# Moving two thirds of a hidden-state product from the sort stage to the gather stage of a graph layer

### What is the reference?

```python
h = relu(layernorm(x))
edge_in = concat([h[src], h[dst], edge_attr])           # (50000, 576)
msg = relu(edge_in @ W1.T + b1) @ W2.T + b2
agg = segment_sum(msg, src)                             # (3125, 256)
xr, xz, xn = split(agg @ W_ih.T + b_ih)                 # 3 x (3125, 256)
hr, hz, hn = split(h @ W_hh.T + b_hh)
r, z = sigmoid(xr + hr), sigmoid(xz + hz)
n = tanh(xn + r * hn)
out = x + (1 - z) * n + z * h
```

### What does the change do?

- Of the products of h with W_hh only the last 256 columns (`gn`) stay in the sort stage. The transposed h is stored to a table in DRAM, four blocks of it are loaded back ahead, and the first 512 columns are computed as 50 pieces of 256 columns (`hidden`): eight before the first tile of the gather stage, the other 42 after every ninth tile. They are evicted by ScalarE and stored from there.
- Four PSUM banks instead of two take the sorted superchunks, and six pick buffers instead of four let VectorE be three superchunks ahead. For the pieces, the transposes of the gather stage have one bank instead of two.
- The layer norm's statistics are computed in two batches: six blocks in the first chunk, the others in chunks 1 to 4.
- In the setup, TensorE does the folded weights between the counts, not ahead of them.
- The update stage's first gate loads are issued before the gather stage ends; buffers move accordingly.

```diff
+HB = 4
+PR = 3
+STAT_C = (1, 3, 4, 6, 7)
+STAT_A = 6
...
+        nh_tmp = room[:, 2560:2560 + 4 * H].rearrange("p (r n) -> p r n", r=2)
+        hT = room[:, 3584:3584 + 2 * H].rearrange("p (r c n) -> p r c n", r=2, c=2)
...
+        hT_in = room[:, 0:HB * H].rearrange("p (r c n) -> p r c n", r=HB, c=2)
+        g_out = room[:, 2560:2560 + 4 * H].rearrange("p (r n) -> p r n", r=2)
...
-        picks = cut(4160, 4, GR * LN, of=arena_r)
+        picks = cut(4160, 2 * PR, GR * LN, of=arena_r)
...
+        ps_sort = bank[2:6]
+        ps_tr, ps_pre, ps_seg = bank[0], bank[2:6], bank[6:8]
...
-                return [(nodes[0], 0, 1, 2, 3), (nodes[1], 4, 5, 6, 7)]
-            where = (2, 3, 5, 6) if kc == 1 else (0, 1, 4, 5) if kc + 1 < NCH else (0, 1, 2, 3)
+                return [(nodes[0], 0, 1, 2), (nodes[1], 4, 5, 6)]
+            where = (2, 3, 5) if kc == 1 else (0, 1, 4) if kc + 1 < NCH else (0, 1, 2)
             return [(b, *where) for b in nodes]
+
+
+
+        PIECES = 2 * NB
+        EARLY = 2 * HB
+
+        def ps_gh(q):
+            return bank[1 + q % 2 if q < EARLY else 1][:, 0:H]
+
+        def piece_tile(q):
+            return 4 + 9 * (q - EARLY)
...
             def store_nodes(b):
+                sp.wait_ge(hT_ready, b + 1)
+                sp.dma_start(hT_table[:, b, :], hT[:, b % 2, :, :].rearrange("p c n -> p (c n)")
+                             ).then_inc(hT_stored[b % 2], 16)
                 sp.wait_ge(q_ready, b + 1)
                 sp.dma_start(q_v[:, b, :], q_tmp[:, :]).then_inc(q_stored, 16)
-                sp.wait_ge(gh_ready, 2 * b + 2)
                 sp.wait_ge(h_ready, b + 1)
-                sp.dma_start(spill_v[:, b, :], g_tmp[:, b % 2, :]).then_inc(g_stored[b % 2], 16)
+                sp.wait_ge(gn_ready, b + 1)
+                sp.dma_start(spill_v[:, b, 2 * H:GW], nh_tmp[:, b % 2, :]).then_inc(nh_stored[b % 2], 16)
...
+            def load_hT(b):
+                if b >= HB:
+                    sp.wait_ge(gh_psum, 2 * (b - HB + 1))
+                sp.dma_start(hT_in[:, b % HB, :, :].rearrange("p c n -> p (c n)"), hT_table[:, b, :]
+                             ).then_inc(hT_loaded[b % HB], 16)
+
+            def store_gates(b):
+                sp.wait_ge(gh_ready, 2 * b + 2)
+                sp.dma_start(spill_v[:, b, 0:2 * H], g_out[:, b % 2, :]).then_inc(g_stored[b % 2], 16)
...
+                for b in range(HB, NB):
+                    if t - SR < piece_tile(2 * b + 1) + 4 <= t - SR + GRP:
+                        if b == UB:
+                            for r in range(2):
+                                sp.wait_ge(g_stored[r], 16 * (UB // 2))
+                            for r in range(3, UB):
+                                load_gates(r, r)
+                        store_gates(b)
+                        if b + HB < NB:
+                            load_hT(b + HB)
...
+            sp.wait_ge(gh_psum, PIECES)
+            for r in range(2):
+                sp.wait_ge(g_stored[r], 16 * len(range(r, NB, 2)))
+            for r in range(3):
+                load_gates(r, r)
...
-                if s >= 2:
-                    dve.wait_ge(sorted_psum, s - 1)
+                if s >= PR:
+                    dve.wait_ge(sorted_psum, s - PR + 1)
                 for i, t in enumerate(tiles_of(s)):
-                    V.tensor_scalar(picks[:, (2 * s + i) % 4, :], lane_code[:, :], code[:, kc % 2, t % CH:t % CH + 1],
+                    V.tensor_scalar(picks[:, (2 * s + i) % (2 * PR), :], lane_code[:, :], code[:, kc % 2, t % CH:t % CH + 1],
...
-                    if s >= 2:
-                        pick(s)
+                    if s + PR - 1 < SC:
+                        pick(s + PR - 1)
                     if kc == 0:
                         if c == 0:
                             biases()
-                        if 1 <= c <= 5:
-                            moments(range(5 * (c - 1), 5 * c))
-                        if c == 5:
-                            variances()
+                        if 1 <= c <= STAT_A:
+                            moments([c - 1])
+                        if c == STAT_A:
+                            variances(batch_a)
                     if kc == 1 and c == 0:
-                        norms()
+                        norms(0, batch_a)
                         weights()
+                    if 1 <= kc <= 4 and c in STAT_C:
+                        i = STAT_A + (kc - 1) * len(STAT_C) + STAT_C.index(c)
+                        if i < NB:
+                            moments([i])
+                    if kc == 4 and c == 7:
+                        variances(batch_b)
+                    if kc == 5 and c == 1:
+                        norms(1, batch_b)
...
-            def move_gh(b, part):
-                lo, n = ((0, 512), (512, 256))[part]
-                act.wait_ge(gh_psum, 2 * b + part + 1)
-                A.activation(g_tmp[:, b % 2, lo:lo + n], bank[2 + part][:, 0:n], ACT.Copy).then_inc(gh_ready, 1)
+            def move_gn(b):
+                act.wait_ge(gn_psum, b + 1)
+                A.activation(nh_tmp[:, b % 2, 0:H], bank[0][:, 2 * P:2 * P + H], ACT.Copy).then_inc(gn_ready, 1)
+
+            def move_gh(q):
+                b, part = q // 2, q % 2
+                act.wait_ge(gh_psum, q + 1)
+                if part == 0:
+                    if b < 2:
+                        act.wait_ge(nh_stored[b], 16 * len(range(b, NB, 2)))
+                    else:
+                        act.wait_ge(g_stored[b % 2], 16 * (b // 2))
+                A.activation(g_out[:, b % 2, part * H:(part + 1) * H], ps_gh(q), ACT.Copy).then_inc(gh_ready, 1)
...
-                A.activation(tT[:, t % 4, :], ps_tr[t % 2][:, 0:2 * P], ACT.Copy).then_inc(tT_ready, 1)
+                A.activation(tT[:, t % 4, :], ps_tr[:, 0:2 * P], ACT.Copy).then_inc(tT_ready, 1)
...
+            for q in range(EARLY):
+                move_gh(q)
...
+                for q in range(EARLY, PIECES):
+                    if t == piece_tile(q) + 1:
+                        move_gh(q)
...
+            def count(g):
+                pe.wait_ge(bins_made, g + 1)
+                for k in range(g * 7, g * 7 + 7):
+                    for i in range(2):
+                        t = 2 * J * k + i * J
+                        last = T.matmul(bank[7][:, k:k + 1], in_bin[:, t:t + J, :].rearrange("p t b -> p (t b)"),
+                                        ones_b[:, 0:1], start=(i == 0), stop=(i == 1))
+                if g == 6:
+                    last.then_inc(counted, 1)
+
+            def fold_weights(k):
+                for lo, n, one in ((0, 512, bank[1 + 2 * k]), (512, 256, bank[2 + 2 * k])):
                     for c in range(2):
                         last = T.matmul(one[:, 0:n], w2_s[:, c, k * P:(k + 1) * P], wih_s[:, c, lo:lo + n],
                                         start=(c == 0), stop=(c == 1))
                 last.then_inc(wc_psum, 1)
-            for lo, n, one in ((0, 512, bank[5]), (512, 256, bank[0])):
-                for c in range(2):
-                    last = T.matmul(one[:, 0:n], b2_s[:, c:c + 1].to_broadcast([P, P]), wih_s[:, c, lo:lo + n],
-                                    start=(c == 0), stop=(c == 1))
-            last.then_inc(wc_psum, 1)
+
+            def fold_bias():
+                pe.wait_ge(b2_in, 32)
+                pe.wait_ge(wc_ready, 1)
+                for lo, n, one in ((0, 512, bank[0]), (512, 256, bank[1])):
+                    for c in range(2):
+                        last = T.matmul(one[:, 0:n], b2_s[:, c:c + 1].to_broadcast([P, P]), wih_s[:, c, lo:lo + n],
+                                        start=(c == 0), stop=(c == 1))
+                last.then_inc(wc_psum, 1)
 
             pe.wait_ge(iota_ready, 1)
-            for k in range(KN):
-                if k % 7 == 0:
-                    pe.wait_ge(bins_made, k // 7 + 1)
-                for i in range(2):
-                    t = 2 * J * k + i * J
-                    last = T.matmul(bank[7][:, k:k + 1], in_bin[:, t:t + J, :].rearrange("p t b -> p (t b)"),
-                                    ones_b[:, 0:1], start=(i == 0), stop=(i == 1))
-            last.then_inc(counted, 1)
+            for g in range(7):
+                count(g)
+                if g == 1:
+                    pe.wait_ge(wc_in, 32)
+                    fold_weights(0)
+                if g == 3:
+                    fold_weights(1)
+            fold_bias()
...
-                if s >= 2:
-                    pe.wait_ge(sorted_moved, s - 1)
+                if s >= 4:
+                    pe.wait_ge(sorted_moved, s - 3)
                 for g in range(GR):
                     for i, t in enumerate(tiles_of(s)):
-                        last = T.matmul(bank[4 + s % 2][0:LN, g * ROW:(g + 1) * ROW],
-                                        picks[:, (2 * s + i) % 4, g * LN:(g + 1) * LN], rows[:, kc % 2, t % CH, :],
```

(145 more changed lines are left out.)

30 lines of the change are left out of this document (11 added, 19 removed).

### What did one profiled run look like?

One profiled execution on the slowest core, in us unless ns is written; L12 is line 12 of the kernel. 1 busy time (PEld: TensorE's weight loads), 2 busy tenths in 40 slices (PEclk: granted clock), 3 DMA queues, 4 the chain that ended last, 5 costly groups with the idle time before them and its releaser, 6 DMA issues.

```text
span 1008.0 us, 21302 instructions
## 1 busy us (share of the span) xinstructions
PE 906.0 (90%) x5539; PEld 697.2 (69%) x5562; DVE 721.8 (72%) x2218; ACT 510.4 (51%) x1314; POOL 683.2 (68%) x719
## 2 busy tenths in 40 slices
PE   5689999999999986999899989999989999988995
PEld 3466666656666656888787878888878887874553
DVE  7866666646666635877777777777777777766998
ACT  1145555555555543655555555555555555543543
POOL 7446666655666656777777777777777777762877
PEclk9569999999999997999999999999999999998998
DMA  9636666656666558655555555555556555474883
GB/s 300 195 109 203 193 197 205 206 176 198 194 207 195 162 172 243 195 160 158 160 160 160 159 158 159 159 159 160 160 158 162 159 159 159 136 90 128 239 229 115
DMA packets 118668, 176.24 MB, mean 175 GB/s; under 512 B 15184, under 2 KB 88208, under 8 KB 118560
## 3 DMA queue, kind: packets, MB, share of 16 engines
q0 software_dynamic: 33216, 90.48, 31.0%
q1 hardware_dynamic: 80848, 79.98, 28.3%
q10 hardware_dynamic: 4496, 4.47, 1.4%
HBM read 117.62 MB, written 57.23 MB: 173 GB/s over the span
## 4 chain that ended last, share of the span: by engine, by line
PE 29%; DVE 20%; DMA 18%; POOL 14%; issue 13%; ACT 4%; DVEq 2%; ACTq 0%; SPq 0%; POOLq 0%
DMA arena<-q_table,didx 16%; POOL arena L459 14%; PE bank L1064 10%; PE bank L1091 6%; DVE arena_r L603 3%; DVE arena L747 3%; DVE arena_r L611 2%; DVE xs L756 2%; DVE arena L804 2%; PE bank L1155 2%; ACT arena_r L844 2%; PE bank L1092 2%; PE bank L1083 2%; DVE arena L797 1%; DVEq L756 1%
## 5 line engine op out<-in xcount | busy, mean ns | idle before, releaser
L459 POOL DMA_INDIRECT arena<-q_table,didx x416 | 394.8, 949 | 130.3 <-issue 107.6
L445 POOL DMA_INDIRECT sorted_rows<-arena,dest_i x196 | 199.7, 1019 | 138.9 <-ACT arena L851 99.2
L919 ACT ACTIVATE arena<-arena 128x256 f32<-128x256 f32 x416 | 173.8, 418 | 235.3 <-DVE arena L747 235.3
L1155 PE MATMUL bank<-arena,arena_r 128*128 128x257 f32 x832 | 256.2, 390 | 40.5 <-ACT arena L919 36.6
L747 DVE TENSOR_TENSOR arena<-bank,arena 128x256 f32<-128x256 f32 x416 | 174.7, 420 | 116.9 <-DMA arena<-q_table,didx 101.1
L603 DVE TENSOR_SCALAR arena_r<-lane_code,code 128x336 fp32r<-128x336 f32 x392 | 136.3, 394 | 80.7 <-PE bank L1064 80.5
L756 DVE TENSOR_TENSOR xs<-xs,bank 128x257 f32 x416 | 173.6, 417 | 10.0 <-issue 3.3
L1138 PE MATMUL bank<-ident_r,arena_r 128*128 128x128 f32 x416 | 166.9, 401 | 12.3 <-DVE arena_r L741 12.3
L1064 PE MATMUL bank<-arena_r 128*112 128x130 f32 x1176 | 157.7, 276 | 17.6 <-DVE arena_r L603 15.7
L1155 PEld LDWEIGHTS bank<-arena,arena_r 128*128 128x128 f32 x832 | 126.8, 189 | 56.5 <-ACT arena L919 55.3
L1064 PEld LDWEIGHTS bank<-arena_r 128*112 128x112 f32 x1176 | 135.1, 185 | 40.2 <-issue 16.0
(11 more groups left out here) (186 smaller groups left out, 1142.0 us busy)
## 6 DMA issues: line engine op xcount, KB each, us to landing
arena_r<-sorted_rows SPq DMA_DIRECT2D x104, 260.0 KB
spill<-room SPq DMA_DIRECT2D x25, 512.0 KB, 3.4
arena<-in_ea SPq DMA_DIRECT2D x24, 512.0 KB, 4.3
arena<-q_table,didx POOLq DMA_INDIRECT x416
room<-spill SPq DMA_DIRECT2D x13, 512.0 KB, 3.9
arena<-spill SPq DMA_DIRECT2D x12, 512.0 KB, 3.9
xs<-in_x ACTq DMA_DIRECT2D x1, 3200.0 KB, 24.1
q_table<-q_tmp SPq DMA_DIRECT2D x25, 128.0 KB, 4.4
```

Of the source, the lines that this page charges most:

```text
L445: pool.indirect_dma_start(out=sorted_rows, out_offset=bass.IndirectOffsetOnAxis(ap=dest_i[:, kc, c:c + 1], axis=0), in_=rowout[0:LN, s % 8 ...
L459: pool.indirect_dma_start(out=gath[:, t % NG, :], out_offset=None, in_=q_table, in_offset=bass.IndirectOffsetOnAxis(ap=didx[:, t % SR:t % ...
L919: A.activation(m_t[:, t % 4, 0:H], pre[:, t % 4, :], ACT.Relu).then_inc(m_ready, 1)
L1155: T.matmul(ps_seg[t % 2][:, 0:SW], oh[:, t % 8, :].bitcast(F32), m_t[:, t % 4, :], start=True, stop=True).then_inc(seg_psum, 1)
```

### How fast was the old version?

| | |
|---|---|
| time, median of 3 runs | 1010.15 us (1010.13 to 1012.31) |
| profiled execution: its time, its span | 1009.73 us, 1008.0 us |
| busy PE / DVE / ACT / POOL over the span | 906.0 / 721.8 / 510.4 / 683.2 us |
| PE busy, granted clock, 25 to 50 us | 16.00 us, 0.53 |
| PE busy, granted clock, 200 to 250 us | 48.16 us, 1.00 |
| PE busy, granted clock, 700 to 850 us | 139.15 us, 1.00 |
| mean rate of all DMAs | 175 GB/s |

### What was expected?

The prediction took TensorE to bound the sort stage and GpSimd the gather stage. It summed 1010 - 50 (sort chunks) - 9 (start) + 10 (gather stage) = 961 us, and predicted 960 us, range 936 to 988.

### Faster or slower?

The kernel now needs 0.78% more time.

The changed kernel took 1019.08 us (median of 6 runs, 1013.60 to 1024.80) against 1011.60 us for the kernel before on the same chip (1010.13 to 1012.92): a ratio of 1.0078, 95% interval 1.0042 to 1.0113. It is slower by 0.8%; 960 us was forecast. Where some of a kernel's runs were in the chip's slower state, at a lower granted clock, its median and its ratio leave them out.

The account below looks back on a forecast made before the run.

Parts of the forecast that it names:

- level with GpSimd: Sort stage: TensorE's chunk falls from about 13 to 10.5 to 11 us, matching GpSimd's 10.6; saves 50 us over 24 chunks.
- its fixed gap: Sort stage: 0.31 us of GpSimd idle, as each gather shows, added to 1.02 us per scatter; about 10.6 us for eight.
- the statistics and the counts: Start: statistics leave the first chunk and counts no longer queue behind the folded weights, saving another 9 us.
- I gave 10 us back: Gather stage: 10 us added to the forecast, as pieces just about fill TensorE's idle time and one transpose bank tightens the loop.
- 42 us of TensorE work: Gather stage: 42 pieces of 256 columns, about half of 2.0 us each, add some 42 us on TensorE.
- 40 us of idle: Gather stage: GpSimd sets the pace, leaving TensorE 0.1 us a tile, about 40 us over 416 tiles.
- the single bank: Gather stage: one transpose bank instead of two tightens the loop through ScalarE; part of the 10 us given back.
- Eight early pieces fall into the pause: Between sort and gather stages: eight pieces run in the pause, with no time added for them in the sum.
- The strongest way to be slower: Gather stage: single bank and pieces lift a tile from 1.25 to 1.42 us, 70 us in all, giving about 1021; slower 0.05.
- the 59 I had assumed: Forecast savings: 50 us over the sort stage's chunks and another 9 us at the start.

### Why was the prediction wrong?

The change made the kernel slower, 1019.08 against 1011.60 us, where 960 was forecast. **The main cause: the moved products cost time where they went and gave none where they were taken from.** In the sort stage TensorE's work was no longer what counted, GpSimd's scatters and their landings were: with two products of 512 columns put back into every chunk (eight superchunks of 256 edges) the kernel took 1015.61 us, no more than without them, and a chunk 12.31 us against 12.33. In the gather stage the pieces took one of the two transpose banks as well as TensorE's time, and the stage grew from 527.6 to 552.9 us. The pause between the two grew from 13.1 to 22.9 us.

- **The limit of the sort stage before was read rightly, the next one was not.** I wrote that TensorE sets the pace; its 47.91 busy us of 50 and its share of the chain bear that out, and where nothing stalls a chunk of the changed kernel does take 10.0 us (its chain has the same step at 180.03 and 190.04 us). That 10.5 to 11 us a chunk would remain, "level with GpSimd", and 50 us be saved over 24 chunks, is the step that failed: a chunk fell only from 13.30 to 12.33 us. I had priced GpSimd by its busy time and its fixed gap, 10.6 us for eight scatters of 1.02 us. A scatter of the changed kernel takes 1.11 us on average between 100 and 330 us, so eight with their gaps take 11.3 us (an estimate); the other 1.0 us is waiting, which I had put at nothing. A scatter must have landed before the fourth after it starts, and the late ones in the chain took 5.70 to 6.56 us from start to landing, against 5.0 us for four scatters. At the slower pace before, four scatters took 6.5 us and this wait was all but hidden: 6.4 us in all before scatters and none before evictions, now 9.8 and 31.3 us. With the edge loads left out a chunk took 11.53 us and the kernel 997.06 us. How the waiting divides between late landings and the stretches in which TensorE runs at half its clock stays open.
- **What the stage did gain came from the rest of the change.** With the two products put back, the scatters still ran from 43.0 to 345.9 us, where they ran from 41.8 to 373.6 before. About 9 us of that lie in the first four chunks (the same step of chunk 4 moved from 88.82 to 79.37 us), as I had said of the statistics and the counts. The other 20 chunks gained 1 us each; deeper banks and earlier picks are the likely reason, but weren't run apart.
- **The gather stage was sized with the wrong room and the wrong sharer.** I gave 10 us back, by 42 us of TensorE work filling 40 us of idle. The work by itself cost nothing: added to the kernel before, with its two banks, it left 1008.76 us. One bank by itself cost nothing either: without the products of the pieces the changed kernel's stage took 523.2 us. Both together in the kernel before gave 547.1 us and 1031.42 us. Most transposes then wait until ScalarE has emptied the bank (they start 0.14 to 0.15 us after that), and tiles come 1.19 to 1.22 us apart and not 1.11, against GpSimd's 1.25: the likely reason that what a piece holds up isn't made good before the next. I named the single bank, as tightening the loop, but only as a side term; it was the difference between a cost of 19.5 us and none. The room was larger than I took it for, too: a TensorE busy 184.73 us in 200 still had space for all 42 pieces. The other 6 us of the stage's growth stay open.
- **The pause was taken as free.** "Eight early pieces fall into the pause" overlooked that they stand in order ahead of the first tile, behind a load of h that took 4.24 us and a store of gates that took 5.97 us. From the start of the last scatter to the first transpose it took 12.0 us before, 21.7 in the changed kernel and 9.8 with the early pieces left out.
- **The strongest way to be slower was named,** with the bank and the pieces as its mechanism and 1021 us as its time, but at a chance of 0.05. That 1021 us comes so near to 1019.08 is luck: its 70 us in the gather stage were three times the 25 measured, and the sort stage, 25.9 us shorter, paid back less than half of the 59 I had assumed.

Of why the pieces got a bank to themselves: the Trainium skill, PSUM — Partial Sum Buffer, section "PSUM bank collisions raise a hardware error", states that two engines on the same bank and partitions at once collide even at different columns. By that rule the unused half of a transpose bank could have held the pieces only with a wait more between TensorE and ScalarE. No run here shows a collision, and none tried one.

### What carries over to other kernels?

Moving work off a bound engine pays only as far as the next limit. For an engine that issues transfers, busy time isn't the whole of that limit: where a transfer has to land before the fourth after it, its late landings count too, here 5.70 to 6.56 us where four transfers took 5.0. Put the removed work back as a dummy: if the time stays, the removal had bought nothing. And count what moved work takes with it: here a second buffer whose loss cost nothing until the engine had no slack left to hide the wait.

### What did the runs show of the hardware?

- TensorE's granted clock fell to 0.50, the lower of its two levels, for stretches of the changed kernel's sort stage, after TensorE had waited for ScalarE: one such wait, up to 237.82 us, was 1.95 us, and the clock (the third number from the end) reads as follows around it.

```profile
225.00:238.90 13.90, 10.95 (x70) 8.05 (x72) 9.22 (x28) 7.86 (x19) 10.04 (x10) 0.93 0.63 189
238.90:248.30 9.40, 9.15 (x33) 6.18 (x33) 3.63 (x9) 3.00 (x7) 5.69 (x7) 0.50 0.64 186
248.30:256.70 8.40, 8.40 (x38) 7.26 (x37) 4.87 (x16) 3.60 (x9) 6.47 (x7) 0.50 0.55 174
```

  At 0.50 TensorE is busy throughout (8.40 of 8.40 us) and holds the stage up for that stretch. Yet the low clock alone doesn't explain the lost time: with two products more in each chunk the clock averaged 0.99 from 100 to 300 us, against 0.86, and the scatters ended within about 2 us of the same time.
- In the changed kernel 21 of 196 scatters keep GpSimd for over 1.5 us instead of 0.94; before it was 8. With the two products put back two of them start at 246.00 us (2.07 us) and at 257.89 us (1.94 us). A run of four picks on VectorE falls into each:

```profile
246.57 1.30 DVE L661 TENSOR_SCALAR arena_r<-lane_code,code 128x336 fp32r<-128x336 f32 x4
...
258.32 1.29 DVE L661 TENSOR_SCALAR arena_r<-lane_code,code 128x336 fp32r<-128x336 f32 x4
```

  The Trainium skill, GPSIMD Engine Reference, section "Specifications", lists GpSimd's SBUF interfaces as shared with VectorE, with contention for VectorE instructions in a 2-port mode or with two SBUF inputs. No run here shows whether the picks are of that kind, and none tested the coincidence.
